# Queries and the MLPs' first layer: one matmul of 128 stationary columns or four of 32

## The chip, the cores and the metric

The kernel runs on all 8 cores of one Trainium2 chip. Every core works on one element of the batch, with the same program and its own inputs, and no core waits for another. The time is the device time of the slowest core, in microseconds (us). A profiled execution records the instructions of every core; its span runs from the first to the last instruction of a core. TensorE appears as two engines in it: PE, the matmuls, and PEld, the loads of stationary operands. A matmul's start is measured, its end is modelled. DVE is VectorE, ACT is ScalarE, POOL is GpSimd, SP is the queue that issues the weights' transfers.

## The reference, cut to what matters

Four layers on a state `x` of 112 rows by 512 (for one element of the batch) and a context of 375 rows by 512, all in float32:

```python
# L0, L3: latent attention; queries from the latents, keys and values from context and latents
q = latents @ q_w + q_b                      # 112 x 512
kv = concat([ctx, latents]) @ kv_w + kv_b    # 487 x 1024
out = softmax(mask(q @ k.T / 32)) @ v @ out_w + out_b + residual
out = gelu(rmsnorm(out) @ mlp_w1 + mlp_b1) @ mlp_w2 + mlp_b2     # 512 -> 2048 -> 512
# L1: two cross attentions of 16 heads of 128 (wq, wk, wv: 512 x 2048), each after a layer norm
qh = layer_norm(x) @ wq + bq                 # 112 x 2048
x = x + softmax(qh @ kh.T / sqrt(128)) @ vh @ wo + bo
x = x + gelu(layer_norm(x) @ w_fc1 + b_fc1) @ w_fc2 + b_fc2
# L2: one cross attention of 16 heads of 32, then an MLP of the same size
```

What the change touches is the two kinds of products `h @ w` whose left side is the normed state: the queries and the first layer of each MLP.

## The kernel before, in words

Everything is kept turned: a product's output has the features in partitions and the 112 rows of the state as its columns. The normed state lies in `hT`, 4 pieces of 128 features by 112 columns. Weights come in units of 1 MB: a unit of the queries or of the MLP's first layer holds 512 input features by 512 output features. So a query item and an `fc1` item have the same shape: for each of 4 chunks of 128 output features (`c`), 4 matmuls over the input pieces (`k`) accumulate in one PSUM region of 128 partitions by 112 columns. The stationary operand is a 128x128 piece of the raw float32 weights, the moving operand is `hT[:, k, :]`, 128x112, float32. The profile shows two weight loads and two matmuls for each such matmul, 32 of each for an item. There are 11 query items (one for each group of four 128-wide chunks: L0 one, L1 eight, L2 one, L3 one) and 16 `fc1` items (4 MLPs of 4), 27 in all.

All the other large products go through `mm3` (lines 541 to 543): operands split into a high and a low part, three products of reduced float32, with 376 to 512 moving columns. ACT and DVE make these parts of the weights ("split", lines 722 and 862).

One kind of matmul works with 32 stationary columns before the change already: the product of the probabilities with the values in the layers with heads of 32 (`pv`, line 637). For each tile `t` of context rows it issues four matmuls, each with 128x32 of V as its stationary operand, into 32 partitions of one PSUM bank.

The order of all engines' work is one list, `PLAN`, written out by `make_plan`. Each engine walks the list and does its part of every item, in order, so an engine that waits for one item holds back all its later ones. Around the items of the change:

- `mlp(m)`: `fc1(0)`, split of `w2(0)`, split of `w2(1)`, `fc1(1)`, `fc2(0)`, then `fc1(2)`, `fc2(1)`, `fc1(3)`, `fc2(2)`, `fc2(3)`, with the splits of the later `w2` before the `fc1` of the same number. `fc2(0)` needs ACT's gelu of `fc1(0)`, DVE's split of it and the split of `w2(0)`. On ACT the gelu of `fc1(0)` stands ahead of the split of `w2(0)`.
- `head_attention(g)`: the query of the next group stands between a `pv` (line 629) and a turn of probabilities (`turn`, transposes, line 616). This holds for the queries 2, 3, 4, 6, 7 and 8.
- `boundary(i)`: residual add, norm, turn of the normed state (line 660), then `resid` (DVE adds the next bias row `brow`, which POOL's queue fetched, line 523, to the state, line 960), and behind it the queries 1, 5, 9 and 10 or an MLP.

The scores (line 599) need the queries split by DVE.

Of the kernel before, what the change touches and what calls it, by code (L numbers as in the profile page):

```python
# [27 lines left out]
B, LQ, LC, D = 8, 112, 375, 512  # L28
P = 128
# [9 lines left out]
H_ORDER = (0, 2, 1, 3)  # L39
# [319 lines left out]
def program(nc, ctx_d, xt_d, x_d, w_d, vec_d, rows_d, value_rows_d, mask_int_d, mask_bool_d, out_d):  # L359
    with ExitStack() as st:  # L360
        def sb(name, shape, dt=F32):
            return st.enter_context(nc.sbuf_tensor(name, shape, dt))
# [27 lines left out]
        hT = sb("hT", [P, KC, LQ])  # L390
# [9 lines left out]
        KV_B, S_B, T_B, Q_B, PV_B, O_B = bank[0:2], bank[2:4], bank[4], bank[5], bank[6], bank[7]  # L400
# [22 lines left out]
        def in_raw(unit, piece):  # L423

            return raw_in[HOME[unit][0]][piece], 16 * ARRIVAL[unit]

        def raw_of(unit):
            return raw[:, HOME[unit][0], :]
# [37 lines left out]
        def half_bank(banks, c):  # L466

            return banks[c // 2][:, c % 2 * LQ:(c % 2 + 1) * LQ]

        def before(users, item, back):  # L470

            n = users.index(item) - back
            return users[n] if n >= 0 else None
# [64 lines left out]
        def _(pe):  # L538
            def mm3(out, lhs, rhs, start, stop):
# [2 lines left out]
                pe.matmul(out, lhs(HI), rhs(LO), start=False, stop=False)  # L542
                return pe.matmul(out, lhs(LO), rhs(HI), start=False, stop=stop)  # L543

            def bank_free(free, users, item, back, *more):
                old = before(users, item, back)
                if old is not None:
                    pe.wait_ge(*free(old, *more))

            def keys(item, g, c):  # L550
                L, w = OF[g], [split_of(("k", g), s).rearrange("p (k f) -> p k f", k=KC) for s in (HI, LO)]
                if L.kind == "latent":
                    pe.wait_ge(x_split, LAYERS.index(L) // 4 + 1)
                bank_free(kv_free, KV_USERS, item, 2)
                b = KV_B[KV_USERS.index(item) % 2]
                for k in range(KC):
                    pe.wait_ge(*split_done(("k", g), k // 2))
                    last = mm3(b[:, 0:L.cols], lambda s: w[s][:, k, c * P:(c + 1) * P], lambda s: ctx[:, s, k, 0:L.cols], k == 0, k == KC - 1)
                last.then_inc(k_mm, 1)

            def values(item, g, t):
                unit = ("v", g)
                w = [split_of(unit, s).rearrange("p (k f) -> p k f", k=KC) for s in (HI, LO)]
                bank_free(kv_free, KV_USERS, item, 2)
                b = KV_B[KV_USERS.index(item) % 2]
                t0, m = OF[g].tiles[t]
                for k in range(KC):
                    pe.wait_ge(*split_done(unit, k // 2))
                    last = mm3(b[0:m, :], lambda s: ctx[:, s, k, t0:t0 + m], lambda s: w[s][:, k, :], k == 0, k == KC - 1)
                last.then_inc(v_mm, 1)  # L570

            def query(item, g):
                w = raw_of(("q", g)).rearrange("p (k f) -> p k f", k=KC)
                if g == 0:
                    pe.wait_ge(xt_in, 16)
                bank_free(tq_free, T_USERS, item, 1, 0)
                bank_free(tq_free, Q_USERS, item, 1, 1)
                for c in range(GC):
                    for k in H_ORDER:
                        pe.wait_ge(*in_raw(("q", g), k // 2))  # L580
                        if g in QUERY_NORM:
                            h_ready(QUERY_NORM[g], k)
                        last = pe.matmul(half_bank((T_B, Q_B), c), w[:, k, c * P:(c + 1) * P], hT[:, k, :],  # L583
                                         start=k == H_ORDER[0], stop=k == H_ORDER[-1])
                    if c % 2 == 1:
                        last.then_inc(q_mm, 1)

# [76 lines left out]
            def fc1(item, m, u):  # L664
                w = raw_of(("w1", m, u)).rearrange("p (k f) -> p k f", k=KC)
                bank_free(s_free, S_USERS, item, 2)
                b = S_B[S_USERS.index(item) % 2]
                for c in range(GC):
                    for k in H_ORDER:
                        pe.wait_ge(*in_raw(("w1", m, u), k // 2))  # L670
                        h_ready(MLP_NORM[m], k)
                        last = pe.matmul(b[:, c * LQ:(c + 1) * LQ], w[:, k, c * P:(c + 1) * P], hT[:, k, :],  # L672
                                         start=k == H_ORDER[0], stop=k == H_ORDER[-1])
                last.then_inc(f1_mm, 1)

            def fc2(item, m, u):
# [8 lines left out]
            def h_ready(i, k):  # L685

                pe.wait_ge((h_act, h_dve)[k // 2], 2 * i + k % 2 + 1)
# [3 lines left out]
            for item in PLAN:  # L691
                if item[0] == "keys":
                    keys(item, *item[1:])
                elif item[0] == "values":
                    values(item, *item[1:])
                elif item[0] == "query":
                    query(item, *item[1:])
                elif item[0] == "scores":
                    scores(item, *item[1:])
                elif item[0] == "turn":  # L700
                    turn(item, *item[1:])
                elif item[0] == "pv":
                    pv(item, *item[1:])
                elif item[0] == "out":
                    out(item, *item[1:])
                elif item[0] == "turn_h":
                    turn_h(item, *item[1:])
                elif item[0] == "fc1":
                    fc1(item, *item[1:])
                elif item[0] == "fc2":  # L710
                    fc2(item, *item[1:])
# [147 lines left out]
        def _(dve):  # L859
# [108 lines left out]
            def layernorm(item, i):  # L968
                kind, _, _, eps = NORMS[i]
                if kind == "turn":  # L970
                    return
                src = y if kind == "rms" else x
                dve.wait_ge(added, i + 1)
                step(dve.bn_stats(stats[0:LQ, :], src[0:LQ, :]))
                step(dve.bn_aggr(moments[0:LQ, :], stats[0:LQ, :]))
                mean, var = moments[0:LQ, 0:1], moments[0:LQ, 1:2]
                if kind == "rms":

                    step(dve.scalar_tensor_tensor(rstd[0:LQ, 1:2], mean, mean, var, ALU.mult, ALU.add))
                    var = rstd[0:LQ, 1:2]  # L980
                dve.tensor_scalar(rstd[0:LQ, 0:1], var, eps, None, ALU.add).then_inc(variance, 1)
                dve.wait_ge(powered, POWERED.index(i) + 1)
                if kind == "rms":
                    dve.tensor_scalar(z[0:LQ, :], src[0:LQ, :], rstd[0:LQ, 0:1], None, ALU.mult).then_inc(normed, 1)
                else:
                    dve.tensor_scalar(z[0:LQ, :], src[0:LQ, :], mean, rstd[0:LQ, 0:1], ALU.subtract, ALU.mult).then_inc(normed, 1)
# [145 lines left out]
```

## Time and profile before

| | |
|---|---|
| three runs | 569.08, 569.54, 573.68 us; median 569.54 |
| profiled execution | 569.39 us; span of the slowest core (core 7) 567.6 us |
| spans of the eight cores | 561.5 to 567.6 us |
| mean granted TensorE clock, core 7 | 0.946 of full speed |
| busy: PE, PEld, DVE, ACT, POOL | 508.1, 431.2, 310.0, 294.7, 14.5 us |
| weight transfers | 152 of 512 KB; 84.19 MB moved in all, 148 GB/s over the span |

A busy time is the union of an engine's records. The chain that ended last is followed back from the last instruction, at each step to what released it. A row of the timeline merges neighbouring instructions of one line on one engine: start, length, engine, line, operation, operands, count, and in brackets the idle time before it with what ended it. The granted clock has two levels here, full (2.4 GHz) and half (1.2 GHz), and a window's figure is the mean over it.

### The profile page before, as it was taken

How to read it: one execution, taken by the hardware profiler on the slowest of the kernel's cores; microseconds unless marked ns; L12 is line 12 of the kernel's file. 1: busy time of each engine (PE TensorE's matmuls, PEld its weight loads, DVE VectorE, ACT ScalarE, POOL GpSimd, SP SyncE). 2: the span in 40 equal slices, each digit the busy share in tenths (PEclk: the TensorE clock that was granted, in tenths of full speed). 3: DMA queues.
4: the chain of work that ended last, by engine and by line, in shares of the span. 5: the costliest groups of instructions: out<-in, count | busy, mean ns of one | idle time of the engine just before them, and what ended most of it. 6: DMA issues, size and time to landing. Idle time of an engine off the chain costs nothing.

```text
span 567.6 us, 8825 instructions; the slowest of 8 cores (561.5 to 567.6 us)
## 1 busy us (share of the span) xinstructions
PE 508.1 (90%) x3224; PEld 431.2 (76%) x3224; DVE 310.0 (55%) x681; ACT 294.7 (52%) x634; POOL 14.5 (3%) x33
## 2 busy tenths in 40 slices
PE   3899997976989999969999999989688998988697
PEld 3667676865879999858989899888555797865596
DVE  1566924644465656744565656565357265376363
ACT  2437836451565656723565656464357365376361
POOL 0000000010000000010000000000000100000000
PEclk9889999987999999997999999999877999987899
DMA  8997049990240726490090908479920089620000
GB/s 186 286 303 245 0 101 262 303 252 6 50 174 1 210 88 199 139 245 27 1 291 6 282 16 249 173 249 298 321 79 2 18 244 296 217 75 1 18 1 17
DMA packets 24281, 84.19 MB, mean 148 GB/s; under 512 B 3088, under 2 KB 3968, under 8 KB 24240
## 3 DMA queue, kind: packets, MB, share of 16 engines
q1 hardware_dynamic: 22976, 81.17, 47.0%
q0 software_dynamic: 976, 2.08, 1.3%
q8 instruction: 28, 0.46, 0.4%
q10 hardware_dynamic: 288, 0.37, 0.3%
q14 instruction: 13, 0.11, 0.1%
HBM read 83.37 MB, written 0.23 MB: 147 GB/s over the span
## 4 chain that ended last, share of the span: by engine, by line
PE 70%; DVE 14%; DMA 8%; ACT 5%; issue 2%; SPq 1%; POOL 1%; ACTq 0%
PE bank L541 14%; PE bank L543 13%; PE bank L542 13%; PE bank L672 9%; PE bank L599 6%; DMA brow<-bias_rows 6%; DVE wsp L862 5%; PE bank L583 5%; PE bank L616 5%; PE bank L629 3%; ACT wsp L722 2%; DMA raw<-weights 2%; DVE prob L943 2%; DVE prob L931 2%; ACT prob L781 1%
## 5 line engine op out<-in xcount | busy, mean ns | idle before, releaser
L862 DVE TENSOR_TENSOR wsp<-raw,wsp 128x1024 fp32r<-128x1024 f32 x98 | 117.3, 1223 | 35.4 <-ACT wsp L722 35.1
L722 ACT ACTIVATE wsp<-raw 128x1024 fp32r<-128x1024 f32 x98 | 100.2, 1056 | 16.9 <-PE bank L543 14.3
L541 PE MATMUL bank<-ctx,wsp 128*128 128x376 f32 (+1 forms) x176 | 65.1, 370 | 1.9 <-DVE wsp L862 1.9
L599 PE MATMUL bank<-K,Q 32*112 32x488 f32 (+2 forms) x240 | 51.6, 412 | 15.9 <-DVE Q L862 12.6
L672 PEld LDWEIGHTS bank<-hT,raw 128*128 128x128 f32 x512 | 61.7, 200 | 4.6 <-issue 3.7
L672 PE MATMUL bank<-hT,raw 128*128 128x112 f32 x512 | 62.1, 283 | 3.0 <-ACT hT L723 3.0
L542 PE MATMUL bank<-ctx,wsp 128*128 128x376 f32 (+1 forms) x176 | 61.5, 349 | 0.0
L543 PE MATMUL bank<-ctx,wsp 128*128 128x376 f32 (+1 forms) x176 | 61.4, 349 | 0.0
L541 PE MATMUL bank<-wsp,ctx 128*128 128x512 f32 (+3 forms) x140 | 59.6, 426 | 0.2 <-DVE wsp L862 0.2
L583 PE MATMUL bank<-hT,raw 128*128 128x112 f32 x352 | 47.8, 301 | 11.8 <-DMA hT<-x_t 9.1
L542 PE MATMUL bank<-wsp,ctx 128*128 128x512 f32 (+3 forms) x140 | 57.4, 410 | 0.0
L543 PE MATMUL bank<-wsp,ctx 128*128 128x512 f32 (+3 forms) x140 | 57.3, 410 | 0.0
L583 PEld LDWEIGHTS bank<-hT,raw 128*128 128x128 f32 x352 | 46.3, 215 | 12.8 <-issue 12.0
L722 ACT ACTIVATE V<-bank 128x512 f32<-128x512 f32 (+3 forms) x35 | 21.0, 599 | 63.3 <-PE bank L543 63.3
L599 PEld LDWEIGHTS bank<-K,Q 32*112 32x112 f32 (+1 forms) x240 | 30.7, 193 | 27.1 <-DVE Q L862 13.2
L616 PE MATMUL bank<-ident,prob 112*128 112x112 f32 (+3 forms) x272 | 40.1, 280 | 8.7 <-DVE prob L943 8.5
L616 PEld LDWEIGHTS bank<-ident,prob 112*128 112x128 f32 (+3 forms) x272 | 32.2, 153 | 16.8 <-issue 13.1
L541 PEld LDWEIGHTS bank<-ctx,wsp 128*128 128x128 f32 x176 | 33.6, 191 | 6.3 <-issue 4.8
L781 ACT ACTIVATE prob<-prob,low 112x488 f32<-112x488 f32 (+1 forms) x48 | 31.7, 664 | 11.7 <-DVE low L931 11.5
L863 DVE SCALAR_TENSOR_TENSOR K<-bank,vec,K 128x375 fp32r<-128x375 f32 (+2 forms) x44 | 27.5, 624 | 14.4 <-ACT K L723 14.4
L543 PEld LDWEIGHTS bank<-ctx,wsp 128*128 128x128 f32 x176 | 33.9, 193 | 1.3
L542 PEld LDWEIGHTS bank<-ctx,wsp 128*128 128x128 f32 x176 | 33.9, 193 | 1.0
(87 smaller groups left out, 721.0 us busy)
## 6 DMA issues: line engine op xcount, KB each, us to landing
raw<-weights SPq DMA_DIRECT2D x152, 512.0 KB, 7.3
brow<-bias_rows POOLq DMA_DIRECT2D x9, 224.0 KB, 7.3
raw<-ctx_t SPq DMA_DIRECT2D x2, 375.0 KB, 10.3
hT<-x_t ACTq DMA_DIRECT2D x1, 224.0 KB, 8.1
x<-x_rows SPq DMA_DIRECT2D x1, 224.0 KB, 13.2
out<-x SPq DMA_DIRECT2D x1, 224.0 KB, 2.4
mask_i<-mask_int SPq DMA_DIRECT2D x1, 164.1 KB, 13.2
vec<-vectors ACTq DMA_DIRECT2D x1, 138.0 KB, 9.4
```

Source lines behind the costliest of these rows:

```text
L541: pe.matmul(out, lhs(HI), rhs(HI), start=start, stop=False)
L542: pe.matmul(out, lhs(HI), rhs(LO), start=False, stop=False)
L543: return pe.matmul(out, lhs(LO), rhs(HI), start=False, stop=stop)
L583: last = pe.matmul(half_bank((T_B, Q_B), c), w[:, k, c * P:(c + 1) * P], hT[:, k, :], start=k == H_ORDER[0], stop=k == H_ORDER[-1])
L599: last = pe.matmul(S_B[S_USERS.index(user) % 2][0:LQ, 0:L.cols], Q[r, a, c * LQ:(c + 1) * LQ], K[r, slot, b, 0:L.cols], start=(a, b) == (H ...
L616: last = pe.transpose(b[0:m, n * LQ:(n + 1) * LQ], prob[0:LQ, score_row(g, SCORE[g, c] + j), t0:t0 + m], ident[0:LQ, 0:LQ])
L629: last = pe.matmul(PV_B[:, 0:LQ], V[0:m, g % 2, t, c * P:(c + 1) * P], PT[0:m, CHUNK[g, c] % 2, t * LQ:(t + 1) * LQ], start=t == 0, stop=t ...
L672: last = pe.matmul(b[:, c * LQ:(c + 1) * LQ], w[:, k, c * P:(c + 1) * P], hT[:, k, :], start=k == H_ORDER[0], stop=k == H_ORDER[-1])
L722: return act.activation(dst, src, ACT.Copy, scale=scale)
L781: act.activation(row, src, ACT.Exp, bias=low[0:LQ, n % 8:n % 8 + 1], scale=-1.0, accum_out=den[0:LQ, n % 8:n % 8 + 1]).then_inc(s_exp, 1)
L862: return dve.tensor_tensor(dst, src, hi.bitcast(F32), ALU.subtract)
L863: return dve.scalar_tensor_tensor(dst, src, bias, hi.bitcast(F32), ALU.add, ALU.subtract)
```

## The change

A helper issues four matmuls in place of one: the 128 stationary columns are cut into four of 32, and each of the four writes its own 32 partitions of the same PSUM region, with the same moving operand. The query items and the `fc1` items call it; waits, order, PSUM regions and what is signalled behind each item stay. All the records of both kinds then carry the helper's line, 549.

```diff
+            def by_columns(out, lhs, rhs, start, stop):
+
+                for j in range(4):
+                    r = slice(32 * j, 32 * (j + 1))
+                    last = pe.matmul(out[r], lhs[:, r], rhs, start=start, stop=stop)
+                return last
+
...
-                        last = pe.matmul(half_bank((T_B, Q_B), c), w[:, k, c * P:(c + 1) * P], hT[:, k, :],
-                                         start=k == H_ORDER[0], stop=k == H_ORDER[-1])
+                        last = by_columns(half_bank((T_B, Q_B), c), w[:, k, c * P:(c + 1) * P], hT[:, k, :],
+                                          k == H_ORDER[0], k == H_ORDER[-1])
...
-                        last = pe.matmul(b[:, c * LQ:(c + 1) * LQ], w[:, k, c * P:(c + 1) * P], hT[:, k, :],
-                                         start=k == H_ORDER[0], stop=k == H_ORDER[-1])
+                        last = by_columns(b[:, c * LQ:(c + 1) * LQ], w[:, k, c * P:(c + 1) * P], hT[:, k, :],
+                                          k == H_ORDER[0], k == H_ORDER[-1])
```

## Rows read from the trace of the kernel before

**Rows 1.** The page: engine busy, instruction transfers, the chain's shares by engine.

```profile
PE 508.1 (90%) x3224; PEld 431.2 (76%) x3224; DVE 310.0 (55%) x681; ACT 294.7 (52%) x634; POOL 14.5 (3%) x33
...
q8 instruction: 28, 0.46, 0.4%
...
PE 70%; DVE 14%; DMA 8%; ACT 5%; issue 2%; SPq 1%; POOL 1%; ACTq 0%
```

**Rows 2.** Groups by line and shape: busy us, mean ns of one, idle before.

```profile
L672 PE MATMUL bank<-hT,raw 128*128 128x112 f32 x512 | 62.1, 283 | 3.0 <-ACT hT L723 3.0
...
L583 PE MATMUL bank<-hT,raw 128*128 128x112 f32 x352 | 47.8, 301 | 11.8 <-DMA hT<-x_t 9.1 <-ACT hT L723 1.9 <-DMA raw<-weights 0.6
...
L637 PE MATMUL bank<-turned,V 128*32 128x112 f32 x192 | 8.3, 288 | 0.0
...
L672 PEld LDWEIGHTS bank<-hT,raw 128*128 128x128 f32 x512 | 61.7, 200 | 4.6 <-issue 3.7
```

**Rows 3.** The chain that ended last, pieces in order: start us, us, what.

```profile
119.71 9.32 DMA brow<-bias_rows
...
156.41 3.59 PE bank L583 x32
...
337.13 3.57 PE bank L583 x32
```

**Rows 4.** Timeline of an `fc1` item between two `fc2` items, 107.0 to 111.5 us.

```profile
107.06 0.40 PE L543 MATMUL bank<-wsp,hidden 128*112 128x512 f32 x1
...
107.29 3.72 PE L672 MATMUL bank<-hT,raw 128*128 128x112 f32 x32
...
111.08 0.39 PE L542 MATMUL bank<-wsp,hidden 128*112 128x512 f32 x1
```

**Rows 5.** Timeline of 32 `pv` records with 32 columns, 62.1 to 63.2 us.

```profile
61.89 0.40 PE L543 MATMUL bank<-wsp,O 128*112 128x512 f32 x1
62.21 0.98 PE L637 MATMUL bank<-turned,V 128*32 128x112 f32 x32
63.12 0.31 PE L616 MATMUL bank<-ident,prob 112*128 112x112 f32 x1
```

**Rows 6.** Timeline of two shorter `pv` runs, 77.9 to 80.4 us.

```profile
78.10 0.40 PE L637 MATMUL bank<-turned,V 128*32 128x112 f32 x8
...
78.96 1.10 PE L637 MATMUL bank<-turned,V 128*32 128x112 f32 x24
...
80.33 0.40 PE L542 MATMUL bank<-wsp,ctx 128*128 128x512 f32 x1
```

**Rows 7.** Timeline of query 3 and the transposes behind it, 182.5 to 187.2 us.

```profile
182.92 3.74 PE L583 MATMUL bank<-hT,raw 128*128 128x112 f32 x32
186.49 0.45 PE L616 MATMUL bank<-ident,prob 112*128 112x112 f32 x3
```

**Rows 8.** Timeline of two `pv` runs at the lower clock, 429.0 and 515.2 us on.

```profile
429.66 1.35 PE L637 MATMUL bank<-turned,V 128*32 128x112 f32 x24
...
515.86 1.72 PE L637 MATMUL bank<-turned,V 128*32 128x112 f32 x32
```

**Rows 9.** Windows: busy by engine, granted clock, DMA share, GB/s; the last MLP's `fc1(0)`.

```profile
535.30:541.80 6.50, 6.49 (x32) 6.50 (x33) 0.99 (x3) 0.20 (x1) 0.00 (x0) 0.53 0.12 28
```

**Rows 10.** Timeline of L1's MLP, `fc1(0)` to `fc2(0)`, 371.0 to 379.0 us.

```profile
371.28 7.37 PE L672 MATMUL bank<-hT,raw 128*128 128x112 f32 x64 [1.25 <-ACT hT L723]
...
375.11 1.09 ACT L824 ACTIVATE prob<-bank,vec 128x112 f32<-128x112 f32 x4 [3.64 <-PE bank L672]
...
378.57 0.45 PE L541 MATMUL bank<-wsp,hidden 128*112 128x512 f32 x1
```

**Rows 11.** Timeline of L0's MLP, `fc1(0)` to `fc2(0)`, 86.4 to 98.5 us.

```profile
95.18 0.69 DVE L960 TENSOR_TENSOR xb<-x,brow 112x512 f32<-112x512 f32 x1 [6.87 <-DMA brow<-bias_rows]
...
98.11 0.46 PE L541 MATMUL bank<-wsp,hidden 128*112 128x512 f32 x1 [1.58 <-DVE wsp L862]
```

**Rows 12.** Waits, longest in total first: us in total, times, longest us.

```profile
PE bank L599 <- DVE Q L862: 12.6, 3, 5.7
```

## The prediction, written before the changed kernel ran

> **What bounds the kernel now.** I read the page first, for the engine that sets the end: PE is busy 508.1 us of the span of 567.6, and 70% of the chain that ended last lies on it, 14% on DVE, 8% on transfers [rows 1]. So PE's time in the changed items counts almost wherever PE is not waiting, and the question is where it is. The groups by line and shape give the size of the lever: 512 records of `fc1` with 62.1 us and 352 of the queries with 47.8 us [rows 2], 110 us together in 27 items of 32 records. The chain in order shows which of them lie on it: six queries between attention items, as the first and the last of [rows 3], but not the queries behind a norm, where a transfer of `brow` of some 9 us is on the chain instead (there are four such, one stands in [rows 3]). The timeline gives the pace inside an item and what a neighbour costs.
>
> **The pace of an item.** Untiled, 32 records take 3.72 us from the first start to the modelled end [rows 4]. One record lasts 0.283 us [rows 2], so 31 steps take 3.44 us: 0.111 us a step. What they wait for is the load of 128 stationary columns, busy 61.7 us beside the matmuls' 62.1 [rows 2].
>
> The kernel already holds the new form: `pv`, line 637, four matmuls of 32 stationary columns into four times 32 partitions, 112 moving columns, float32. Its 32 records take 0.98 us [rows 5], eight take 0.40 us [rows 6]. The difference is 24 records, six passes of four, in 0.58 us: 0.097 us a pass. A pass of four does what one untiled record does, so the four run side by side, and a step falls from 0.111 to 0.097 us. An item becomes 128 records, 32 passes: 0.98 us and 24 more passes of 0.097, 3.31 us. **The item itself: 0.41 us less** than 3.72.
>
> **What going in and out costs.** The rows of `pv` show that the engine runs dry between the two forms. In, behind a product of 512 columns: the run begins 0.08 us before the modelled end of its neighbour (61.89 + 0.40 = 62.29, start 62.21) [rows 5]; the untiled item begins 0.17 us before it (107.46, start 107.29) [rows 4]. Costs 0.09. Out, into a product of 512 columns, measured at its second matmul: 80.33 is 0.27 us after the end of the run (78.96 + 1.10 = 80.06) [rows 6], untiled 111.08 is 0.07 after 111.01 [rows 4]. Costs 0.20. Out into transposes: 63.12 is 0.07 before the end at 63.19 [rows 5], untiled 186.49 is 0.17 before 186.66 [rows 7]. Costs 0.10.
>
> **Item by item.**
> - `fc1(2)` and `fc1(3)` of all four MLPs lie between `fc2` products without a wait [rows 4]: -0.41 + 0.09 + 0.20 = -0.12 us, eight times: **-1.0**.
> - The six queries between a `pv` and transposes: -0.41 + 0.09 + 0.10 = -0.22, six times: **-1.3**. The entry behind line 629 is taken as that behind 512 columns.
> - `fc1(0)` and `fc1(1)` run as one. In L1's MLP both take 7.37 us; less 32 steps of 0.111 leaves 3.82 for the first, so it ends at 375.10, and ACT starts its gelu at 375.11, having waited 3.64 us for it [rows 10]. `fc2(0)` at 378.57 hangs on that ACT work and DVE's behind it, 3.46 us later. With the first item at 3.31 us that chain moves up by 0.51; `fc1(1)` then ends before `fc2(0)` can start, its own gain is spent waiting, and so is the way out. So -0.5 there, and in L2's MLP, which follows a product of 512 columns and pays the way in, -0.4. In L3's MLP the first item runs at a granted clock of 0.53 [rows 9], mostly the lower level, 6.50 us for its 32 records; `pv` at that level needs (1.72 - 1.35) / 2 = 0.185 us a pass [rows 8], so 32 passes take 1.72 + 24 x 0.185 = 6.16. That is -0.3, up to -0.5 for the part that the 6.50 leaves out (the last record's length). I take -0.4. In L0's MLP DVE waited 6.87 us for `brow`, until 95.18, and `fc2(0)` at 98.11 waits for DVE [rows 11]; the transfer starts at the norm and does not move: 0. Together **-1.3**.
> - Query 10 is followed by products of the keys without a wait: -0.41 + 0.20 = **-0.2**.
> - Queries 1, 5 and 9: PE waits 12.6 us in three waits for DVE's split of the queries [rows 12], and DVE is held by `brow` (119.71 to 129.03, [rows 3]). Query 0 is held by its inputs, 9.1 us of them a wait for `x_t` [rows 2]. What covers them is the transfer; were it gone, up to 0.4 each would show. **0**.
>
> Sum: -1.0 - 1.3 - 1.3 - 0.2 = -3.8 us. The profiled execution took 569.39 us, 0.15 under the median of 569.54, so the forecast is **565.6 us**. What PE gains is handed on to ACT and DVE, whose splits are late next in some attention stretches (14% of the chain on DVE); that and the rounding of 0.01 us in the steps let me give this case 564 to 567.5.
>
> **What the trace does not show: long runs.** The longest tiled run has 32 records; an item now issues 128 matmuls and 128 loads in a row, two items 512. Whether instructions come that fast is the unknown. From below: nothing, since 24 records of `pv` came in 0.58 us, 24 ns apiece [rows 5, 6], and an item asks for the same 0.097 / 4 = 24 ns. From above: instructions come by transfers, 28 of 0.46 MB in all, in 0.4% of 16 engines' span [rows 1], which is 36 us, 1.3 us each. The records of PE and PEld now number 6448 [rows 1]; the change adds 3 x 864 of each, 5184, so by the same bytes a record some 22 transfers. If PE stood still for each, that is 29 us. I take nothing, as the nearest row is the same form at the same pace; 1.3 us also fits into an item of 3.3 us when it is asked for in time.
>
> The Trainium skill, "TensorE: Matmul & The Clock Gate", section "Wait — 56ns, not 53.3ns?", says that with hardware decode off the sequencer's microcode spends about 62 ns on each matmul, which binds once the array's work is shorter. As an estimate from that page an item of 128 would take 7.9 us and the 27 items some 115 us more, 685 us. The records of `pv` came at 24 ns apiece [rows 5, 6], so within so short a run the trace speaks against it; for longer ones no row here does.
>
> **Rivals.**
> 1. *Instructions come too late* (slower). Place: the inside of each item, behind what is queued ahead. For it: four times as many in a row as the trace has, and the DMA engines are often full when an MLP runs. Against it: the pace of `pv`, and 28 transfers already made while PE was busy 90% of the span. By 22 stalls of 1.3 us: 565.6 + 29 = 594 us. It decides once the stalls exceed the gain of 3.8 us, that is 0.17 us a transfer; 1% slower needs 0.43 us. The page's 62 ns would act at the same place. Chance 0.12.
> 2. *More than I count comes through*: the waits that I took as fixed give way, because `brow` and the splits start earlier when the work ahead of them ends earlier. Four queries and five items of the first pairs at 0.4 us each: 3.6 us more, 562.0 us. For it: DVE and ACT are busy only 55% and 52%. Against it: `brow` waits on the norm itself. Chance 0.15.
> 3. *No gain from the form*: moving columns limit the pass, or the splits of ACT and DVE take PE's place in the attention stretches. Then only the MLPs' first pairs or nothing remains: 568.5 us, down to 569.5. For it: DVE's 14% of the chain. Against it: PE idles little there, and 0.097 against 0.111 is measured. Chance 0.13.
>
> The forecast has the remaining 0.60. About 1% (5.7 us) is what a measurement of this kernel can tell from no change. The range that leaves out the slow rival and little else is 561 to 569.5 us. Faster by over 1% means below 563.8: most of rival 2 and a small part of the forecast, 0.20. Slower by over 1%: rival 1, 0.11. Within 1%: 0.69.
>
> **What would show it.** Line 549 should have 3456 records on PE, 128 an item; a lone `fc1` run 3.3 us long and a query run the same; `fc2`'s second matmul 0.27 us behind the end. `fc2(0)` of L1's MLP should begin 0.5 us sooner after `fc1(0)`'s start, with an idle stretch of PE ahead of it that was not there, and that of L0's MLP at the same distance from its `brow`. PE's chain share should fall a little and DVE's rise. The prediction is wrong if the steps inside long runs come out above 0.111 us, if gaps appear at regular counts of records, if the clock granted in these stretches falls, or if a split or a transfer stands where the gain should be.

## The result, and the profile after

The changed kernel is slower: 584.83 us, median of four runs (581.6 to 585.45), against 569.31 us for the kernel before on the same chip (four runs, 568.12 to 573.68). The ratio is 1.026 with an interval of 1.022 to 1.030. The forecast was 565.6, and the range ended at 569.5. Medians are taken over all executions; ratios and their intervals leave out those in which one half of the chip ran longer at a lower clock. The profiled execution took 585.45 us, with a span of 583.7 on core 4 (before: 569.39 and 567.6, core 7).

The page of the changed kernel, the lines that answer to [rows 1, 2]:

```profile
PE 508.1 (87%) x5816; PEld 421.3 (72%) x5816; DVE 310.5 (53%) x681; ACT 294.8 (51%) x634; POOL 14.6 (2%) x33
...
q8 instruction: 48, 0.79, 0.6%
...
PE 68%; DVE 14%; DMA 8%; ACT 5%; issue 4%; SPq 1%; POOL 1%; ACTq 0%
...
L549 PE MATMUL bank<-hT,raw 128*32 128x112 f32 x3456 | 101.2, 278 | 30.8 <-issue 15.8
L549 PEld LDWEIGHTS bank<-hT,raw 128*32 128x32 f32 x3456 | 93.1, 118 | 38.7 <-issue 35.6
```

The busy time did what was forecast: the two groups of 62.1 and 47.8 us have become one of 101.2. But the span grew by 16, so PE stands still for longer, and the last two rows say why: "issue" is time in which the engine waited for nothing that the profile shows. In the waits of the changed kernel (total us, times, longest) it is a line of its own:

```profile
PEld bank L549 <- issue: 35.6, 25, 7.8
...
PE bank L549 <- issue: 15.8, 8, 5.2
```

The weight loads' 35.6 us also hold the first query's wait at the start. PE's eight waits are what the kernel before did not have. The timeline of PE on core 4 shows six of them (start, length, count, and in brackets the idle time before the row; the other two end at 462.40 and 475.86):

```profile
88.65 3.34 PE L549 MATMUL bank<-hT,raw 128*32 128x112 f32 x129 [1.47 <-ACT hT L730]
96.72 1.16 PE L549 MATMUL bank<-hT,raw 128*32 128x112 f32 x20 [4.73 <-issue]
...
105.25 2.69 PE L549 MATMUL bank<-hT,raw 128*32 128x112 f32 x103
108.46 0.91 PE L549 MATMUL bank<-hT,raw 128*32 128x112 f32 x25 [0.51 <-issue]
...
111.97 0.40 PE L543 MATMUL bank<-wsp,hidden 128*112 128x512 f32 x1
112.29 3.27 PE L549 MATMUL bank<-hT,raw 128*32 128x112 f32 x128
115.50 0.49 PE L541 MATMUL bank<-wsp,hidden 128*112 128x512 f32 x1
115.82 0.40 PE L542 MATMUL bank<-wsp,hidden 128*112 128x512 f32 x1
...
371.91 4.66 PE L549 MATMUL bank<-hT,raw 128*32 128x112 f32 x185 [1.24 <-ACT hT L730]
376.89 1.93 PE L549 MATMUL bank<-hT,raw 128*32 128x112 f32 x71 [0.32 <-issue]
...
388.68 0.76 PE L549 MATMUL bank<-hT,raw 128*32 128x112 f32 x18
391.44 4.54 PE L549 MATMUL bank<-hT,raw 128*32 128x112 f32 x110 [2.00 <-issue]
...
486.77 2.71 PE L549 MATMUL bank<-hT,raw 128*32 128x112 f32 x104 [0.25 <-ACT hT L729]
494.66 1.35 PE L549 MATMUL bank<-hT,raw 128*32 128x112 f32 x24 [5.18 <-issue]
...
561.70 3.42 PE L549 MATMUL bank<-hT,raw 128*32 128x112 f32 x111
565.76 0.80 PE L549 MATMUL bank<-hT,raw 128*32 128x112 f32 x17 [0.64 <-issue]
```

The item at 112.29 is undisturbed: 3.27 us, where the kernel before took 3.72 [rows 4]. The others are torn in two, after 129, 103, 185, 18, 104 and 111 records. The pauses look irregular, but they are not. If all of PE's instructions are counted (loads, matmuls, semaphore instructions, about 12,350), the first instruction behind every pause has a number that leaves 187 when divided by 256: 1467, 1723, 7355, 7611 and so on, on all eight cores, 67 pauses. The change adds 5184 records and 20 instruction transfers of 16 KB [rows 1 and the page above]; 5184 / 20 = 259, so a transfer brings about 256 instructions. In the trace each pause ends 1.2 to 1.6 us after such a transfer has landed. PE has run to the end of one block, and the next is not there. The transfers come one for each block and one block ahead: core 4 has 48 of them for its 12,347 instructions, and on no core did one begin earlier than 1.3 us before PE entered the block in front of the one that it brings. Of the 67 pauses 59 stand in the MLPs' first layers. The other eight, one on each core and 3.8 to 6.0 us long, stand in query 10 (the rows at 486.77 and 494.66).

**What the pauses sum to.** From start to start they last 0.5 to 6.0 us each, seven to ten on a core, 14.7 to 19.0 us per core, 17.9 on core 4. On the six cores 0 to 3, 6 and 7 the span grew by 9.1 to 13.7 us and the pauses sum to 14.7 to 19.0; core by core the rest is -4.0 to -8.9, on average -6.2 us. That fits a gain of the new form of about the size forecast, 3.8 us, but does not measure it: part of a pause lies in time in which PE would have waited for DVE, and these sums count only the pauses inside the runs of line 549. A further 14 of 0.5 to 2.2 us, at the same remainder and as far behind a landing, stand in the second layers' products (lines 541 and 543) behind such runs.

**A second cost behind a pause.** Windows around the first of them (busy us and instructions of PE, PEld, DVE, ACT and POOL, granted clock, share of the DMA engines, GB/s):

```profile
88.60:91.70 3.10, 3.05 (x128) 3.06 (x129) 0.00 (x0) 0.24 (x1) 0.00 (x0) 1.00 0.85 211
91.70:96.60 4.90, 0.29 (x13) 0.14 (x2) 0.00 (x0) 4.60 (x8) 0.00 (x0) 0.82 0.99 326
96.60:102.00 5.40, 5.28 (x121) 5.28 (x123) 5.18 (x7) 0.27 (x1) 0.00 (x0) 0.53 0.21 83
```

The 128 records before the pause took 3.1 us at the full clock, the 121 after it 5.4 us at a granted clock of 0.53, nearly the lower of the two levels. So this pause cost 4.99 us, and the work behind it 2.4 more. That is the price at this place: over the whole span core 4 had no more time at half clock than before (64.2 us against 72.7), the others 1.9 to 17.1 us more. In the pause the DMA engines were 99% busy with weights at 326 GB/s.

On cores 4 and 5 something further stands: their granted clock reads 0.81 for 67.1 and 61.6 us in all, a value that no core of the kernel before shows in its profiled execution. They are the two with the largest growth, 17.7 and 18.4 us. It is not what makes the kernel slow: in the run of 581.6 us no core's mean clock was below 0.940.

### The profile page after: what moved, and what is told of

It reads as the page before. It is cut to its first block, busy times and chain, and to the rows that moved or that the text cites. A ratio compares the mean times of both kernels' runs of the same rounds, so it can differ in the third digit from the quotient of the medians.

```text
span 583.7 us, 14009 instructions; the slowest of 8 cores (572.2 to 583.7 us)
## 1 busy us (share of the span) xinstructions
PE 508.1 (87%) x5816; PEld 421.3 (72%) x5816; DVE 310.5 (53%) x681; ACT 294.8 (51%) x634; POOL 14.6 (2%) x33
## 4 chain that ended last, share of the span: by engine, by line
PE 68%; DVE 14%; DMA 8%; ACT 5%; issue 4%; SPq 1%; POOL 1%; ACTq 0%
PE bank L541 14%; PE bank L549 13%; PE bank L543 13%; PE bank L542 13%; PE bank L606 6%; DMA brow<-bias_rows 5%; PE bank L623 5%; DVE wsp L869 5%; PE bank L636 3%; DMA raw<-weights 2%; DVE prob L950 2%; ACT wsp L729 2%; DVE prob L938 2%; ACT prob L788 1%; PE bank L644 1%
## 5 line engine op out<-in xcount | busy, mean ns | idle before, releaser
L549 PE MATMUL bank<-hT,raw 128*32 128x112 f32 x3456 | 101.2, 278 | 30.8 <-issue 15.8
L549 PEld LDWEIGHTS bank<-hT,raw 128*32 128x32 f32 x3456 | 93.1, 118 | 38.7 <-issue 35.6
L729 ACT ACTIVATE wsp<-raw 128x1024 fp32r<-128x1024 f32 x98 | 100.2, 1056 | 17.9 <-PE bank L543 16.3
L623 PE MATMUL bank<-ident,prob 112*128 112x112 f32 (+3 forms) x272 | 42.2, 291 | 8.3 <-DVE prob L950 8.1
L831 ACT ACTIVATE prob<-bank,vec 128x112 f32<-128x112 f32 x64 | 17.5, 360 | 41.4 <-PE bank L549 41.4
L950 DVE TENSOR_SCALAR prob<-prob,rden 112x488 f32<-112x488 f32 (+2 forms) x80 | 33.0, 437 | 2.0
```

The lines of the kernel that those rows point to most:

```text
L549: last = pe.matmul(out[r], lhs[:, r], rhs, start=start, stop=stop)
L623: last = pe.transpose(b[0:m, n * LQ:(n + 1) * LQ], prob[0:LQ, score_row(g, SCORE[g, c] + j), t0:t0 + m], ident[0:LQ, 0:LQ])
L729: return act.activation(dst, src, ACT.Copy, scale=scale)
L950: dve.tensor_scalar(row, row, rden[0:LQ, m % 8:m % 8 + 1], None, ALU.mult).then_inc(s_prob, 1)
```

## The experiments

The theory: PE fetches blocks of 256 instructions, one ahead; within a tiled item a block lasts about 3 us, and where the next takes longer, PE stands. The first rival: the pause belongs to the place (the first pair, its weights, its buffers). The second: the weights' transfers are the whole cause, so that limiting them removes the pauses. All experiments ran on a second chip on which the kernel before took 581.04 us (13 runs; two of 64, queries alone, the shift, and the limit in the changed kernel) and 580.94 us (6 runs, the others); ratios are to those. The changed kernel itself was not run there; at its ratio of 1.026 it would take some 596 us, an estimate. The times in the expectations are at the first chip's level and are read here as ratios to 569.31.

### Two of 64 columns

```diff
-                for j in range(4):
-                    r = slice(32 * j, 32 * (j + 1))
+                for j in range(2):
+                    r = slice(64 * j, 64 * (j + 1))
```

> The cut is into two of 64 columns instead of four of 32, in the same 27 items. Theory (instructions come late): the long pauses inside the tiled runs are waits for the next 16 KB of PE's instructions; an item now has 64 matmuls and 64 loads, half of the four-way cut, so a block of 256 lasts some 5 us and most pauses vanish. An undisturbed run keeps its 3.02 us from first to last start (0.097 us a pass), pauses fall from some 18 us to at most 5, and the time is 566 to 571 us. Rival (tiled runs themselves pause, in proportion to the tiled records): half of the pauses stay, 9 us, and the time is 574 to 578 us. Rival (64 columns gain nothing): runs of 3.4 us and 570 us or more.

Measured: 577.0 us, ratio 0.990 (0.978 to 1.002). From its page:

```profile
q8 instruction: 34, 0.56, 0.4%
...
L549 PE MATMUL bank<-hT,raw 128*64 128x112 f32 x1728 | 97.2, 275 | 15.8 <-DMA hT<-x_t 8.9
```

PE's idle time here is named by the transfer of the inputs, no longer by "issue"; of the eight cores one has one pause, of 1.18 us. An undisturbed run takes 3.03 us from its first to its last start, as with four of 32 (3.02). Half the instructions give the same pace: a block now lasts twice as long, and the transfer is hidden. The interval of the time reaches beyond 1, so that a shorter time is not shown; but the rival of pauses in proportion to the tiled records, 574 to 578 us or 1.008 to 1.015, lies outside it.

### The cut in the queries alone, and in the first layers alone

```diff
 # queries only: fc1 as before
-                        last = by_columns(b[:, c * LQ:(c + 1) * LQ], w[:, k, c * P:(c + 1) * P], hT[:, k, :],
-                                          k == H_ORDER[0], k == H_ORDER[-1])
+                        last = pe.matmul(b[:, c * LQ:(c + 1) * LQ], w[:, k, c * P:(c + 1) * P], hT[:, k, :],
+                                         start=k == H_ORDER[0], stop=k == H_ORDER[-1])
 # first layers only: the same edit at the queries' call
```

> The four-way cut in the 11 query items alone; the MLPs' first layer is as before. Theory (instructions come late): a query item of 128 matmuls and 128 loads passes one block boundary, and as the items before it use a block only every 13 us or more, the next block is mostly there: 0 to 3 us of pauses, six queries 0.2 us shorter each, 567 to 571 us. Rival (tiled runs pause by themselves): 11 of the 27 items keep their share of the pauses, some 7 us, 574 us or more.

> The four-way cut in the 16 items of the MLPs' first layer alone, queries as before. Theory (blocks of instructions): an MLP has four such items within some 28 us, so blocks are used up every 3 to 6 us there and pauses remain, 8 to 15 us in all, now at other records, since the program ahead is shorter; ratio 1.01 to 1.025. Together with the queries alone (0.995) it gives about what the whole change costs. Rival (pauses come with the mix of both): ratio below 1.005.

Measured: queries alone 579.49 us, ratio 0.995 (0.991 to 0.9999), no pause on any core; first layers alone 590.94 us, ratio 1.020 (1.014 to 1.025), six to eight pauses a core, 8.0 to 15.1 us, all at remainder 187. A query in the first kernel's timeline:

```profile
179.79 0.82 PE L636 MATMUL bank<-prob,V 128*128 128x112 f32 x6
180.54 3.27 PE L549 MATMUL bank<-hT,raw 128*32 128x112 f32 x128
183.74 0.51 PE L623 MATMUL bank<-ident,prob 112*128 112x112 f32 x3
```

A query item is as dense as an `fc1` item, yet it runs through. With the queries alone cut, the next block had landed 3.2 to 17.7 us before PE entered it inside a query; in eight of the ten queries with such a boundary the block ahead of it had lasted 7.9 to 19.5 us, in slower work. The queries were forecast to give 1.5 us and by their ratio gave 2.7, with an interval from nearly 0 to 5. Most of the loss lies in the first layers, but not all: query 10, which follows the cut layers of L2's MLP in the changed kernel, pauses there on every core and pauses on none when the queries alone are cut. That fits the two parts (0.995 x 1.020 = 1.015) falling short of the 1.026 of the whole on the first chip, which they were expected to give. With the first layers alone one more pause a core, of 2.9 to 5.3 us, stands in a product of the second layer.

### The same work, shifted by 64 instructions

```diff
+            for i in range(16):
+                pe.matmul(PV_B[:, 0:LQ], ident[:], ident[:, 0:LQ], start=True, stop=True)
```

> The four-way cut, with 16 float32 matmuls of 128 columns (64 instructions: 32 loads, 32 matmuls) on PE at the very start, while it waits for its first inputs. Theory (blocks of 256 instructions): every block boundary moves 64 instructions earlier in the program, so the pauses move by 32 matmul records: the one after record 128 of the first MLP's pair comes at about 96, the one after 103 of the next item at about 71, the one after 18 of the second MLP's last item falls out of that item. Rival (a pause belongs to a place in the item, a semaphore or a weight piece): the same records as before, 128, 103, 18. Time 580 to 588 us either way.

The sixteen matmuls at PE's start write a bank that is not yet in use. Measured: 592.04 us (one run), six to eight pauses a core in the runs of line 549, 7.6 to 14.3 us, and two more on each core, of 2.2 to 5.7 us, in products of the second layers. Its timeline, slowest core (7), the last row one of those two:

```profile
89.36 7.22 PE L549 MATMUL bank<-hT,raw 128*32 128x112 f32 x220 [1.48 <-ACT hT L732]
97.34 1.15 PE L549 MATMUL bank<-hT,raw 128*32 128x112 f32 x36 [0.76 <-issue]
...
376.58 4.26 PE L549 MATMUL bank<-hT,raw 128*32 128x112 f32 x101 [2.28 <-issue]
...
390.73 0.77 PE L541 MATMUL bank<-wsp,hidden 128*112 128x512 f32 x1 [3.71 <-issue]
```

All pauses again have the remainder 187, counted with the 64. In the pair of L1's MLP 71 records followed the pause at 376.89 of the changed kernel; here 101 follow it: the pause moved 30 records and as many loads to the front, with the few semaphore instructions between them the 64 that were put in. In the first pair the expected pause behind record 96 came on no core: PE passed that boundary, now behind record 97, and paused at the next, behind record 220. The shift had moved the start of the block ahead of that boundary to 7.2 us before the pair, and the next block's transfer began 2.9 to 5.5 us before the pair did. Not every boundary at which a pause was expected had one, but none stands elsewhere. The first rival falls.

### Weights limited to one unit at a time

```diff
+                at = UNITS.index(unit)
+                if at > 0:
+                    sp.wait_ge(*in_raw(UNITS[at - 1], 1))
```

SP's queue then issues a unit of weights (1 MB) only when the one before has arrived. This was put into the changed kernel, into the kernel before, and into that with two of 64.

> The four-way cut as it is; SP issues a unit of weights only after the unit before it has landed, so that at most 1 MB of weights is queued ahead of an instruction transfer. Theory (instruction transfers wait behind the weights): the pauses of 1 to 5 us inside tiled runs shrink to below 1.5 us each and below 8 us in all; the time falls by what they lose, unless weights come late at other places (waits for raw would show it). Rival (pauses have nothing to do with transfers): the same pauses, 18 us, at the same records.

> The kernel before, untiled, with the weights sent one unit at a time: the control to the run that did this to the four-way cut and came out 1.4% below the kernel before while it still paused. Theory A (sending one at a time helps by itself, because the bias row's transfer and what hangs on it no longer wait behind many weights): the ratio is 0.97 to 0.985. Theory B (it helps only through the instruction transfers): the ratio is 0.995 to 1.005, and the gain of that run belongs to the cut.

> Two of 64 columns and the weights one unit at a time. If the two effects add, the ratio to the kernel before is that of two of 64 (0.990) times that of one at a time alone (the control of this set); no pauses of instructions inside the runs, as with two of 64 alone. If sending one at a time helped only by shortening pauses, there is nothing left for it to do here and the ratio is 0.990.

| | us | ratio to before | pauses per core |
|---|---|---|---|
| four of 32, one unit | 574.0 | 0.986 (0.976 to 0.996) | 7.9 to 16.0 us, single ones up to 4.5 |
| before, one unit | 568.74 | 0.981 (0.974 to 0.989) | none |
| two of 64, one unit | 565.09 | 0.974 (0.968 to 0.980) | none on six cores, 0.86 and 1.96 us on two |

The first expectation, pauses under 1.5 us and under 8 in all, was missed: the pauses got fewer, but remained. The kernel became faster all the same, and the kernel before shows that this gain is not of the cut: it gets 12.2 us between the medians from the limit alone. The waits say where it comes from. DVE's wait for the bias row in the kernel before on the first chip, and with the queries alone cut on the second, both without the limit:

```profile
DVE xb L960 <- DMA brow<-bias_rows: 33.1, 7, 7.3
```

```profile
DVE xb L967 <- DMA brow<-bias_rows: 36.3, 7, 8.3
```

The same wait in the kernel before with the limit, on the second chip:

```profile
DVE xb L963 <- DMA brow<-bias_rows: 17.2, 7, 3.6
```

The transfer of `brow` (224 KB) shares the DMA engines with the weights; with fewer of them under way DVE waits 15.9 to 19.1 us less. The five kernels without the limit that were profiled on this chip wait 30.9 to 36.3 us, the three with it 14.8 to 19.1. This wait is not all that changed: the mean granted clock over cores and runs rose with the limit, from 0.911 to 0.932, and no run separates the two. PE's busy time hardly differs, 514.3 us with the queries alone cut and 513.2 here, which speaks for the waits. Two of 64 then gives another 3.65 us between the medians (568.74 to 565.09, runs of 566.77 to 571.43 and of 563.17 to 565.63). That is about the 3.8 forecast for the cut, with hardly a pause left, though the spread of the runs allows 1 us as well as 8. It is the fastest kernel of this study and beats both.

### A quiet first pair

```diff
+                if unit == ("w1", 0, 3):
+                    sp.wait_ge(*read_done(("fc1", 0, 1)))
```

The weights from the fourth unit of L0's first layer on are held until the first pair has been read, so that the DMA engines are nearly idle beside it.

> The four-way cut; four units of weights (4 MB) that were sent while the first MLP's fc1(0) and fc1(1) ran are sent only after fc1(1). In the changed kernel the transfer share of that stretch was 0.85 to 0.99, and PE paused 4.99 us there, after the record that needs the block of instructions. Theory (an instruction transfer waits behind weights): the transfer of that block starts within 2 us of the block before it being begun, not 4 to 5.5, and the pause falls to 1.5 us or less. Rival (the transfer is asked for late, or waits for something else): it starts 4 us or more after, and the pause stays at 3 us or more. The other items keep their pauses; the time is some 3 us below the changed kernel, if weights do not come late at fc1(3).

Measured: 597.91 us (one run), not some 3 us below the changed kernel as expected; by the estimate above that one would take 596 here. A window of the first pair, core 0, with the columns as above:

```profile
90.00:95.00 5.00, 5.00 (x151) 5.00 (x144) 0.69 (x1) 0.47 (x2) 0.00 (x0) 0.66 0.01 3
```

The timeline of PE on the same core, with one row of DVE, the one that waits for `brow`:

```profile
89.53 7.95 PE L551 MATMUL bank<-hT,raw 128*32 128x112 f32 x250 [1.47 <-ACT hT L732]
...
90.33 0.69 DVE L969 TENSOR_TENSOR xb<-x,brow 112x512 f32<-112x512 f32 x1 [1.65 <-DMA brow<-bias_rows]
...
98.33 0.39 PE L551 MATMUL bank<-hT,raw 128*32 128x112 f32 x6 [0.85 <-issue]
...
101.62 2.69 PE L551 MATMUL bank<-hT,raw 128*32 128x112 f32 x103
108.42 1.51 PE L551 MATMUL bank<-hT,raw 128*32 128x112 f32 x25 [4.10 <-issue]
```

With the DMA engines 1% busy the pause in the first pair falls to 0.6 to 1.4 us (up to 5.07 before), and from one block's start to the next it takes 3.5 to 4.4 us, against the 3 us that a block lasts. Then the weights that were held back come at once (DMA engines 99% busy from 104.3 to 108.4), and the next pause, at 108, is 4.4 us long (4.4 to 6.3 on the eight cores; there a block takes 10 us or more). So traffic makes the pause long, but a short one is left without it. The last pause of the changed kernel says the same. Its transfers from 561 to 566 us:

```profile
DMA packets 1, 0.02 MB, mean 3 GB/s; under 512 B 0, under 2 KB 0, under 8 KB 0
...
q8 instruction: 1, 0.02, 1.8%
```

The only transfer on the core is that block of instructions; it began 3.9 us after PE had entered the block before, and PE still waited 0.93 us from start to start. So the second rival is only part of it.

## Why the prediction was wrong

- **The pace**: right. 3.27 us for an item from its first start to its end, 3.31 forecast, over 128 records as over the 32 of [rows 5]; 3456 loads of 118 ns lie within 93.1 us, so some four of them run at a time.
- **Ways in and out, lone items**: right. At 112.29 the run begins 0.08 us before its neighbour's end, and the second matmul of `fc2` stands 0.26 us behind the run's end (0.27 forecast). A lone `fc1` gains 0.17 us where 0.12 was forecast, a query between its neighbours 0.23 (0.22 forecast).
- **The first pairs**: missed. In L1's MLP `fc2(0)` was to come 0.5 us sooner after the start of `fc1(0)`; it came 0.29 later (371.91 to 379.49, 7.58 us; before 7.29 [rows 10]). ACT's gelu did begin sooner, 3.33 us after the start instead of 3.83, but DVE waited for `brow` until 376.55 and was the later. That a transfer of `brow` "starts at the norm and does not move" was the assumption for L0; the quiet pair, where the add behind it starts at 90.33, and the limited weights show that it moves with the weights beside it: that add starts 4.9 to 7.1 us after the start of `fc1(0)` in the kernel before, 1.3 to 3.3 with the limit, 0.6 to 0.9 in the quiet pair.
- **Long runs, "I take nothing"**: this is the step that failed, and it decides the sign. The count was right, 22 added transfers against 20 measured, and the upper bound of 29 us held the measured 14.7 to 19.0. The lower end was chosen because 24 and 32 records of `pv` came at 24 ns apiece. But 32 records are 64 instructions, a quarter of a block: no row of `pv` could show what happens when a whole block is used up in 3 us. The other reason, that 1.3 us "fits into an item of 3.3 us when it is asked for in time", took the length of the transfer for the whole wait. The transfer took 0.9 to 2.1 us; but in the pauses on core 4 it began 0.8 to 10.4 us after the block before was entered, PE went on 1.4 us after it landed, and from block to block it took 3.5 to 12.8 us. It also undoes query 10, which was to gain 0.2 us and holds a pause of 3.8 to 6.0 us on every core.
- **Rival 1** is what happened, with the place right ("the inside of each item, behind what is queued ahead") and the price too high for its cause: not 22 times 1.3 us but seven to ten pauses of 0.5 to 6 us, and the lower clock behind a long one. Of the signs that the prediction names for being wrong, gaps at regular counts is the one that came. The chance of 0.12 was too low: four times as many instructions in a row as any row had was a reason to hold the two ends apart, not to take the one.

The Trainium skill, "Runtime: NRT & Kernel Launch", section "Instruction fetch mechanics", says that an engine's instructions come in blocks of 16 KiB, 256 instructions, that the sequencer fetches the next while it executes the current one, and that crossing a block is mostly hidden. The trace agrees on the block (16 KB, about 259 records for each added transfer). That it is hidden holds with the queries alone cut and, but for one pause of 1.18 us on one core, with two of 64 columns; in the whole change with four of 32 PE paused for 14.7 to 19.0 us a core.

The rule of 62 ns a matmul, which the prediction weighed from the Trainium skill, "TensorE: Matmul & The Clock Gate", section "Wait — 56ns, not 53.3ns?", for hardware decode off, does not bind here: 128 records started within 3.02 us, 24 ns apiece, over whole items.

**What stays open.** What sets the moment at which a block's transfer begins: with idle DMA engines it was 1.2 to 1.8 us after the block before was entered in the quiet pair and 3.9 us in the last item, and with the weights limited to one unit 2.0 to 5.0 us at the pauses of the first pair. How much of the limit's gain is the shorter wait for `brow` and how much the clock. Whether the change causes the clock of 0.81 on two cores: on the second chip a kernel without the cut has it on every core.

## What to carry to other kernels

Where one matmul becomes several, count the instructions per microsecond, and not only the array's work: divide 256 by that rate and compare it with the time that a block needs here, 3.5 us at the least and up to 13 beside weight traffic. Take the cut that reaches the pace with the fewest instructions: two of 64 ran as fast as four of 32 and hid nearly all of its transfers. A short run at full pace says nothing on a run longer than a block, and weights that ran far ahead here delayed the bias rows and the instruction blocks that the chain waited for.

## What was not expected of the hardware

- PE's instructions come in blocks of 256, one ahead, and PE stands still at a boundary for 0.5 to 6.0 us when it has used up a block before the next has come; 67 pauses inside the cut items, all at the same remainder, and 14 behind them.
- PE goes on 1.2 to 1.6 us after the landing of a block that takes 0.9 to 2.1 us to transfer.
- Two matmuls of 64 columns run beside each other as fast as four of 32: 3.03 and 3.02 us for the 32 passes of an item, 3.44 to 3.52 for the uncut one.
- Behind a pause of 5 us the work ran at a granted clock of 0.53 over 5.4 us, nearly the lower level.
- Fewer weights under way made the kernel before 1.9% faster (ratio 0.981, 0.974 to 0.989); DVE's wait for the bias rows was 17.2 us, where the kernels without the limit on that chip wait 30.9 to 36.3, and the granted clock rose.
